# Turning the attention scores two groups ahead in three of four graph attentions

## The edit

`LEAD` is how many groups ahead TensorE turns the scores. For the first three attentions it becomes 2: the scores of group g+2 are turned behind tile 9 of group g, the exponentials of g+1 stand behind tile 1 of g on ScalarE, and the turn back of g+1 behind tile 3 of g. VectorE computes the logits of a group ahead of both its one-hots, where one one-hot was ahead of them. The fourth attention (width 64) keeps its order.

```diff
-            TURN, BACK, EXP = (7, 10, 8) if C == 64 else (-1, 11, 7)
+            TURN, BACK, EXP, LEAD = (7, 10, 8, 1) if C == 64 else (9, 3, 1, 2)
...
             def vector_edge_prepare(gi):
                 hs = halves(gi)
                 vector_edge_scores(gi)
-                if layer < 3:
-                    vector_edge_onehot(*hs[0])
                 vector_edge_logits(gi)
-                for half in hs[0 if layer == 3 else 1:]:
+                for half in hs:
                     vector_edge_onehot(*half)
...
             def tensor_pass():
                 tensor_turn_scores(0)
                 tensor_turn_back(0)
+                if LEAD == 2:
+                    tensor_turn_scores(1)
                 for gi in range(NGR):
                     c, n = GR[gi]
-                    if TURN < 0 and gi + 1 < NGR:
-                        tensor_turn_scores(gi + 1)
                     for k in range(n):
                         tensor_tile(c + k)
-                        if k == TURN and gi + 1 < NGR:
-                            tensor_turn_scores(gi + 1)
+                        if k == TURN and gi + LEAD < NGR:
+                            tensor_turn_scores(gi + LEAD)
                         if k == BACK and gi + 1 < NGR:
                             tensor_turn_back(gi + 1)
```

## What the kernel has to compute

```
h = (x @ W).reshape(n, H, C)
e = leaky_relu(s_src[src] + s_dst[dst], 0.2)
m = segment_max(e, dst)
ex = exp(e - m[dst])
alpha = ex / (segment_sum(ex, dst)[dst] + 1e-16)
out = segment_sum(h[src] * alpha[:, :, None], dst)
```

## Baseline

| | |
|---|---|
| time, median of 3 runs | 8891.86 us (8877.31 to 8893.93) |
| profiled execution: its own time, its span | 8884.95 us, 8883.7 us |
| mean granted TensorE clock | 0.77 of full speed |
| GpSimd (POOL) busy | 5595.8 us (63%) |
| TensorE (PE) busy | 5323.4 us (60%) |
| VectorE (DVE) busy | 4046.8 us (46%) |
| ScalarE (ACT) busy | 2224.9 us (25%) |

### Its profile

One profiled execution on the slowest core, in us unless ns is written; L12 is line 12 of the kernel. 1 busy time (PEld: TensorE's weight loads), 2 busy tenths in 40 slices (PEclk: granted clock), 3 DMA queues, 4 the chain that ended last, 5 costly groups with the idle time before them and its releaser, 6 DMA issues. The chain is left out here.

```text
span 8883.7 us, 111137 instructions
## 1 busy us (share of the span) xinstructions
PE 5323.4 (60%) x39647; PEld 4848.2 (55%) x39647; DVE 4046.8 (46%) x8424; ACT 2224.9 (25%) x5853; POOL 5595.8 (63%) x5805
## 2 busy tenths in 40 slices
PE   4555624545466667345445676676889999933333
PEld 3333424445366666344444676676679999922322
DVE  7666524443444444566664454454422222233333
ACT  0000013333144442233322444444111111021221
POOL 7777677777777777777777777777510000057776
PEclk8777667777588886677776888888689999966666
DMA  7655252222244441343433555555178888821111
GB/s 240 206 196 179 50 54 62 64 62 57 53 115 116 115 116 39 110 120 110 120 81 104 151 152 152 151 152 151 25 295 326 329 329 326 329 77 27 27 27 27
DMA packets 440766, 1203.87 MB, mean 136 GB/s; under 512 B 161729, under 2 KB 235330, under 8 KB 399570
## 3 DMA queue, kind: packets, MB, share of 16 engines
q1 hardware_dynamic: 203188, 707.03, 22.8%
q0 software_dynamic: 237024, 489.72, 22.2%
HBM read 1072.84 MB, written 120.95 MB: 134 GB/s over the span
## 5 line engine op out<-in xcount | busy, mean ns | idle before, releaser
L1264 PE MATMUL ps<-pool 128*106 128x128 f32 (+2 forms) x19344 | 2564.6, 301 | 6.2 <-DVE pool L1164 6.2
L1264 PEld LDWEIGHTS ps<-pool 128*106 128x106 f32 (+2 forms) x19344 | 2540.5, 184 | 9.6 <-DVE pool L1164 6.8
L1222 ACT ACTIVATE ACC<-ps 72x256 f32 (+1 forms) x2418 | 1012.4, 419 | 1988.4 <-PE ps L1264 1773.2
L482 POOL DMA_INDIRECT ACC<-t,ACC x416 | 392.6, 944 | 1487.4 <-DVE ps L1793 1360.9
L1243 PE MATMUL ps<-ident,pool 128*128 128x128 f32 (+1 forms) x204 | 90.3, 442 | 1880.9 <-DVE pool L1122 1880.9
L1243 PEld LDWEIGHTS ps<-ident,pool 128*128 128x128 f32 (+1 forms) x204 | 36.7, 180 | 1920.1 <-issue 1920.1
L764 POOL DMA_INDIRECT cnt_d<-pool x806 | 834.2, 1035 | 317.6 <-issue 233.8
L1291 POOL DMA_INDIRECT pool<-a_h,srcT_s x806 | 775.9, 963 | 245.5 <-issue 242.1
L1164 DVE TENSOR_TENSOR pool<-pool,ps 128x1024 f32<-128x1024 f32 (+1 forms) x807 | 928.1, 1212 | 0.0
L1291 POOL DMA_INDIRECT pool<-d_h,srcT_s x806 | 771.4, 957 | 245.6 <-issue 199.3
L1291 POOL DMA_INDIRECT pool<-b_h,srcT_s x806 | 764.3, 948 | 245.5 <-issue 230.6
(11 more groups left out here) (300 smaller groups left out, 6604.8 us busy)
## 6 DMA issues: line engine op xcount, KB each, us to landing
ACC<-cnt_d SPq DMA_DIRECT2D x172, 1600.0 KB, 8.7
pool<-cnt_d SPq DMA_DIRECT2D x88, 1600.0 KB, 8.8
cnt_d<-pool SPq DMA_DIRECT2D x26, 3200.0 KB, 17.0
ACC<-key_d SPq DMA_DIRECT2D x31, 1792.0 KB, 8.7
ACC<-key_d SPq DMA_DIRECT2D x25, 2048.0 KB, 8.0
pool<-seg_d SPq DMA_DIRECT2D x100, 129.0 KB
cnt_d<-pool POOLq DMA_INDIRECT x806
pool<-a_h,srcT_s POOLq DMA_INDIRECT x806
```

Of the source, the lines that this page charges most:

```text
L482: g.indirect_dma_start(out=gb[b][:, k, :], out_offset=None, in_=table, in_offset=bass.IndirectOffsetOnAxis(ap=idx[:, c:c + 1], axis=0)).th ...
L1222: a.activation(win[:, 0:NPL, bass.ds(reg, 128)], pl[0].rearrange("p (i c) -> p i c", c=128), ACT.Copy).then_inc(*(tile_out if last else A) ...
L1264: mm = t.matmul(o, gbr[:, tile % RT, M * i:M * i + M], oh, start=True, stop=True)
```

## On the chip

About level: a run takes 0.28% more time than it did.

The changed kernel took 8910.19 us (median, 8901.03 to 8915.99) where the kernel before took 8883.78 us in the runs beside it (8877.31 to 8893.93). The ratio is 1.0028 with a 95% interval of 1.002 to 1.0036: slower by 18 to 32 us. The profiled execution took 8902.66 us with a span of 8901.3 us, 17.6 us more than the span before; the granted TensorE clock was 0.77 in both.

The account below looks back on a forecast made before the run. The prediction took GpSimd's issue of gathers to bound the first three attentions. Tails of +4.5 us in attentions one and three and 0 in the second made +9 us on 8,892; it forecast 8,900 us, range 8,882 to 8,922.

Parts of the forecast that it names:

- Inside a pass I expect nothing.: Between first and last gather of each pass: no change, because GpSimd's gathers cover the bubbles removed on TensorE.
- 28 tiles are left in place of 22: Tail after the last gather: six more tiles left on TensorE, +4.5 us each in attentions one and three.
- the 1.5 us for TensorE's wait at the early turn back: Within the +4.5 us: about 1.5 more, as TensorE waits behind tile 3 for exponentials ScalarE does behind tile 1.
- the scores no longer wait behind 4.6 us of products: Second attention's tail: the scores' wait for VectorE's products goes and pays for six extra tiles, 0 us in sum.
- The likeliest class: Whole kernel: time within 0.2% of before, chance 0.78; faster by over 0.2% had 0.07, slower 0.15.
- The ring of 48 gather buffers: Held tiles release gather buffers about 2.4 us before GpSimd wants them; if 150 groups came 1 us late, 9,045 us.
- nine issues of 1.25: Ring slack: GpSimd's time until it wants the buffers, set against 6.5 us landing, 0.6 turn and 1.3 for two tiles.
- 6.5 us of landing: Ring slack: landing time, counted with 0.6 us turn and 1.3 for two tiles before the held tiles release their buffers.

## Review

### Why the prediction was right in its direction, and where its sum was off

The prediction was +9 us, from longer ends of the passes, and 8,900 us in all. The direction and the place were right. The main cause of the measured +18 to +32 us: in the changed kernel TensorE's order puts the turn of the last group's scores behind tile 9 of group 48, so six more tiles of matrix products and slot sums are left when the gathers are over, and no gather covers them any more. The time from the last gather to the first load for the slots rose from 72.74 to 90.07 us over the three attentions. With the turn put back behind the last tile, and all else of the change kept, it was 75.15 us and the kernel took 1.0008 of the time before, where the changed kernel took 1.0028; with the turn put back for the last two groups of each pass alone, 75.61 us and 1.0009. From the start of VectorE's last packing of scores to the first load, the three attentions took 14.5, 17.0 and 15.0 us before and 19.6, 21.8 and 19.5 after: +14.4 us for the six more tiles and the waits among them. The other 2.9 us are the packing itself, which began 1.5, 0.3 and 1.1 us later after the last gather.

- "Inside a pass I expect nothing." Nearly right. GpSimd's gathers had 245.5 us of idle time in both kernels for each attention, 0.30 us ahead of each, while TensorE waited 192.0 us less for the packed scores and 185.8 us more for the exponentials. The passes did grow by 3.9 us over three, by the gathers' own durations; that was not foreseen.
- After the last gather 28 tiles are left in place of 22, for +4.5 us in attentions one and three. The mechanism was right; the term measured 6.59 and 5.66 us. The price of the six tiles and of the idle time at the turn back covers it from the turn on: 19.2 us for 14.2 in the first attention, 5.0 us more. Within it, the 1.5 us for TensorE's wait at the early turn back was too small: its two waits grew from 0.74 and 0.66 to 1.99 and 2.36 us, and with the exponentials moved ahead of them the first tail was 3.13 us shorter. What was left out is that the turn itself comes 1.6 us later after the last gather (8.76 for 7.14 us): the products of group 49 stand ahead of the last packing on VectorE, and they wait for six held tiles, four more and the exponentials, where they had waited for twelve tiles.
- In the second attention the scores no longer wait behind 4.6 us of products, and that pays for the six extra tiles: 0. This is the step that failed; the second tail grew by 5.08 us. The products of group 49 still ended right ahead of the last packing (4.60 us from 3404.68), 11.7 us after the last gather, where they were 11.4 before. The prediction gave no count for the wait that was to go. The turn back moved eight tiles earlier, from tile 11 to tile 3, but the turn of the same group's scores now stands ahead of six held tiles: from a group's scores to its turn back are ten tiles where there were twelve. So the wait stayed and nothing paid for the six tiles, which made the stretch from packing to the first load 4.8 us longer. Only with no tile held is it four, and then the second tail was 26.29 us, 2.2 below before.
- The sum was +9 us; the tails gave 17.3 and the passes 3.9, 21.2 in all, inside the measured interval of 18 to 32. The likeliest class was wrong with it: within 0.2% had a chance of 0.78, and 0.28% came. 8910.19 us lies in the range of 8,882 to 8,922. That the forecast of 8,900 came within 10 us of it is in part luck: it started from 8,892, and the kernel before took 8883.78 in the runs beside the changed one, so that 26 us were added where 9 were forecast.
- The ring of 48 gather buffers was called the strongest way to a slower end. It did not happen; no gather waits. The two sums there do not come out as written: nine issues of 1.25 us less 8.4 us are 2.85 us and not 2.4, and 150 us on top of 8,892 are 9,042 and not 9,045. The slack was too small for another reason as well: 6.5 us of landing was the figure of the store of the table and not of a gather. The last gather of group 49 was issued six gathers of 1.25 us ahead of 2200.18, at about 2192.7, and its packing began at 2195.38, so from a gather's start to its use are about 2.7 us, and by that the slack is about 6.6 us, an estimate (11.25 less 2.7, 0.6 and 1.3).

That an early turn back is a cost in itself was tested too. Exponentials and turn back four tiles later, with six tiles held, made the tails 94.36 us, longer; exponentials ahead of tile 0 made them 85.67. The old order of one-hots made them 92.71. None of these takes away most of what the held tiles cost. What stays open is the price of each held tile: with three held the sum of the tails was 83.23 us, half way, but the first tail hardly moved (27.28 us for 27.93).

### What to carry to other kernels

While one engine's issue bounds a loop, a reordering on the others buys nothing inside it, however much idle time it moves (here about 190 us on TensorE, from one wait to another); it acts where the loop ends, so price it there, by what is left to do after the last gather. A longer lookahead on an engine with one instruction order holds back its own finished work: count the tiles between each wait and the end in the new order, and the steps from one wait to the next on every engine in the chain. If a lookahead is wanted for the steady part, let it go for the last groups: that took 14.5 of 17.3 us away here, though in this kernel the lookahead won nothing that shows in the steady part either.

### What the runs showed of the hardware that was not expected

A gather's issue on GpSimd and a VectorE instruction that reads two operands from SBUF lengthen one another when they begin close together, and only one of the two pays. In the timeline of the changed kernel, first attention:

```profile
1471.83 0.23 DVE L1122 COPY pool<-pool 128x128 f32<-128x128 f32 x1 [7.10 <-DMA pool<-a_h,srcT_s]
...
1474.13 0.42 DVE L1139 TENSOR_TENSOR_SCAN pool<-pool 128x128 f32<-128x128 f32 x1
```

and on GpSimd beside it:

```profile
1472.97 0.94 POOL L1289 DMA_INDIRECT pool<-a_h,srcT_s  x1 [0.30 <-issue]
1474.21 1.10 POOL L1289 DMA_INDIRECT pool<-a_h,srcT_s  x1 [0.30 <-issue]
1475.62 0.95 POOL L1289 DMA_INDIRECT pool<-a_h,srcT_s  x1 [0.30 <-issue]
```

The gather that begins 0.08 us into the scan takes 1.10 us, its neighbours 0.94. From 1460 to 2190 us of this pass 36 gathers began inside this scan, 0.06 to 0.17 us after its start. They took 1.12 to 1.01 us, less the later they began, so that every one ended 1.17 to 1.19 us after the scan's start; together they took 3.5 us more than 0.944 each. None of the 71 that began inside a one-hot was longer than 0.95 us, nor any of the 69 inside the products or the 35 inside the first scan (line 1132), which read one operand from PSUM.

What decides is which begins first, to within a few hundredths of a us, and not that the two overlap. In the kernel before, the gathers began between 0.12 us ahead of this scan and 0.04 us after its start. In the same stretch none of them was longer than 0.95 us, but the scan was, up to 0.50 us for 0.42. Its timeline, VectorE and GpSimd:

```profile
1597.92 0.49 DVE L1139 TENSOR_TENSOR_SCAN pool<-pool 128x128 f32<-128x128 f32 x1
...
1597.95 0.94 POOL L1291 DMA_INDIRECT pool<-a_h,srcT_s  x1 [0.30 <-issue]
```

Since the group's period is set by the gathers, nearly the same offset comes back group after group. In the traces this makes up the longer passes. Gathers of over 0.96 us, and what they took beyond 0.945 us each, were 29, 37 and 3 in the three passes before (15.3, 2.4 and 1.1 us) and 62, 3 and 37 after (18.3, 0.1 and 3.9 us; the first pass has three gathers in either kernel, 2.7 to 9.2 us long, beside other work of VectorE): +3.0, -2.2 and +2.8 us, where the passes changed by +3.1, -2.2 and +3.0. In the second pass of the kernel before, the instruction met was another with two operands in SBUF (line 1137): 36 gathers began 0.05 us or more inside it and were over 0.96 us. With logits ahead of the one-hots the first pass took 1021.8 to 1025.8 us over six kernels and the third 1008.7 to 1010.8; with a one-hot first, 1019.9 and 1020.2, and 1006.0 and 1007.3; the second was the other way round, 1006.4 to 1007.4 against 1008.6 and 1010.1. That a shift of these instructions against the gathers is the reason is read from the traces; it was not tested by a run of its own. The Trainium skill, page "SBUF — State Buffer", section "Who interferes with whom", says that a VectorE instruction with two SBUF inputs contends with a GpSimd instruction that reads SBUF. This trace agrees: of the instructions above, only those with two SBUF inputs lengthen the gathers. The same section calls the shared ports an exclusive lock. The traces fit that: in the stretches counted either the scan or the gather is lengthened, never both, and the size is small, 0.10 us a gather on average (3.5 us over 36).
